# A vision-tower kernel: the scan's last product with its operands exchanged, attention scores in four row strips, a narrower gate product, and the image loaded ahead of the weights

## The diff under test

A.v is made with v stationary (128 tokens x 64 values) and A streaming, so that the result comes out already turned (values on the partitions). Its square is summed by a product with a 128x2 matrix of ones per head half; the inverse deviation is spread over the columns by ScalarE, turned by TensorE and multiplied in by VectorE. The attention's scores are made for the four head groups of an image at once, in four strips of 32 rows and into four banks, instead of two at a time. The gate's low-rank product (32 columns) and level 5 of the scan are laid over four strips of 32 columns. The x of the first unit is loaded first, half of the weights are loaded by ScalarE's queue, and half of the first window by it as well. The value product is cut in two parts (`value`, `sum`). The order of stages and their shifts are new.

```diff
+    (SCAN, "near1"), (DEPTH, "sum0"), (FRONT, "turn"), (SCAN, "level2"), (MIX, "shift"), (SCAN, "near2"), (DEPTH, "turn2"), (SCAN, "norm2"),
+    (MIX, "g0"), (MIX, "g1"), (DEPTH, "turn3"), (SCAN, "near3"), (SCAN, "level3"), (DEPTH, "value1"), (DEPTH, "sum1"), (MIX, "low"), (SCAN, "logit"),
+    (SCAN, "level4"), (DEPTH, "o_turn"), (DEPTH, "key"), (DEPTH, "y"), (DEPTH, "rank"), (SCAN, "near"), (SCAN, "near4"), (SCAN, "level5"),
+    (DEPTH, "slot"), (MIX, "add0"), (DEPTH, "scatter"), (MIX, "mus0"), (MIX, "add1"), (DEPTH, "gate"), (DEPTH, "pick"), (SCAN, "level6"),
+    (DEPTH, "select"), (SCAN, "keep"), (MIX, "mus1"), (DEPTH, "q"), (FRONT, "edge0"), (SCAN, "level7"), (FRONT, "edge1"), (FRONT, "gray"),
+    (DEPTH, "k"), (SCAN, "av0"), (SCAN, "av1"), (DEPTH, "under0"), (DEPTH, "score0"), (DEPTH, "under1"), (DEPTH, "soft0"), (DEPTH, "soft1"),
+    (MIX, "r"), (SCAN, "var"), (MIX, "mus4"), (DEPTH, "v"), (FRONT, "norm"), (MIX, "w1"), (DEPTH, "turn0"), (DEPTH, "turn1"), (SCAN, "o_turn"),
+    (MIX, "w2"), (MIX, "k"), (DEPTH, "score1"), (MIX, "add4"), (SCAN, "spread"), (DEPTH, "soft2"), (DEPTH, "soft3"), (DEPTH, "under2"),
+    (SCAN, "totals"), (SCAN, "out"), (DEPTH, "value0"), (DEPTH, "under3"), (SCAN, "diag"), (SCAN, "norm"), (SCAN, "level0"), (SCAN, "near0"),
+    (FRONT, "norm2"), (MIX, "v"), (SCAN, "level1"),
...
-FILLS |= {(DEPTH, f"score{m}"): [D_SCORE(n) for n in (2 * m, 2 * m + 1)] for m in range(PAIRS)}
+FILLS |= {(DEPTH, f"score{img}"): [D_SCORE(QG * img + g) for g in range(QG)] for img in range(IMG)}
...
-    (FRONT, "gray"): -1, (FRONT, "norm2"): 1, (FRONT, "turn"): 1, (MIX, "g0"): 1, (MIX, "g1"): 1, (MIX, "v"): 1, (SCAN, "logit"): 1,
-    (SCAN, "norm"): 1, (SCAN, "norm2"): 1, (SCAN, "spread"): -1, (DEPTH, "o_turn"): 1, (DEPTH, "scatter"): 1, (DEPTH, "score2"): 1,
-    (DEPTH, "score3"): 1, (DEPTH, "turn0"): 1, (DEPTH, "turn1"): 1, (DEPTH, "turn2"): 1, (DEPTH, "turn3"): 1, (DEPTH, "under2"): 1,
-    (DEPTH, "under3"): 1, (DEPTH, "value0"): 1, (DEPTH, "value1"): 1, (DEPTH, "y"): 1,
+    (FRONT, "gray"): -1, (FRONT, "turn"): 1, (MIX, "g0"): 1, (MIX, "g1"): 1, (SCAN, "diag"): -1, (SCAN, "level0"): -1, (SCAN, "level1"): -1,
+    (SCAN, "logit"): 1, (SCAN, "near0"): -1, (SCAN, "norm2"): 1, (SCAN, "spread"): -1, (SCAN, "totals"): -1, (DEPTH, "o_turn"): 1,
+    (DEPTH, "scatter"): 1, (DEPTH, "sum0"): 1, (DEPTH, "sum1"): 1, (DEPTH, "turn2"): 1, (DEPTH, "turn3"): 1, (DEPTH, "value1"): 1, (DEPTH, "y"): 1,
...
-        o_sq = oT
+        o_sq = o_n[:].rearrange("p j d -> p (j d)").rearrange("p (f n) -> p f n", f=FC)
...
@@ SyncE, GpSimd and ScalarE at the start @@
-                for b, at, r, row, n in WINDOW_MOVES:
-                    for img in range(IMG):
-                        first = gray[row:row + 1, img, r, 0:1]
-                        taps_of = bass.AP(tensor=first.tensor, offset=first.offset, ap=[[list(gray[:].ap[0])[0], n], [1, 3], [1, D]])
-                        sp.dma_start(window[3 * at:3 * (at + n), b, img], taps_of).then_inc(window_ready.sem, 16)
+                for img in range(1 if opens(u) else IMG):
+                    fill_window(sp, img)
...
-            for dst, name in CONST_LOADS:
+            load(Unit(None, 0, 0))
+            for dst, name in CONST_LOADS[0::2]:
                 sp.dma_start(dst, a[name]).then_inc(consts, 16)
-            load(Unit(None, 0, 0))
...
+            gray_stage(Unit(None, 0, 0))
+            pool.wait_ge(consts, ALL_CONSTS)
...
+            act.wait_ge(zeroed, PADS)
+            gray_stage(Unit(None, 0, 0))
+            for dst, name in CONST_LOADS[1::2]:
+                act.dma_start(dst, a[name]).then_inc(consts, 16)
+            act.wait_ge(*gray_ready.done(Unit(None, 0, 0)))
+            fill_window(act, 1)
...
@@ GpSimd @@
+                g.tensor_tensor(o_var[:, 1], o_var[:, 0], minus_half[:], ALU.pow).then_inc(o_rstd_ready.sem, 1)
...
@@ ScalarE @@
-                for f in range(FC):
-                    last = s.activation(low_g[f * R:(f + 1) * R], mix.bank(u, M_LOW(1))[0:R, :], ACT.Tanh)
+                for n in range(2):
+                    last = s.activation(low_g[:, n * N // 2:(n + 1) * N // 2], mix.bank(u, M_LOW(1))[n * FC * R:(n + 1) * FC * R, 0:N // 2], ACT.Tanh)
...
-                            last = s.activation(A[left, :, right], src[left].rearrange("p (n t) -> p n t", n=NT * NH), ACT.Copy)
+                            for t in range(2):
+                                part = src[STRIPS[2 * b + t], 0:IMG * NH * H].rearrange("p (i h q) -> p i h q", i=IMG, h=NH)
+                                last = s.activation(to[left, :, t, :, right], part, ACT.Copy)
...
-            def av(img):
-                def stage(u):
-                    act.wait_ge(*scan.filled(u, S_AV(img)))
-                    s.activation(o_sq[:, img], scan.bank(u, S_AV(img))[:], ACT.Square,
-                                 scale=DV ** -0.5).then_inc(o_sq_ready.sem, 1)
-                return stage
-
-            def scan_turn(u):
-                act.wait_ge(*o_sum_ready.done(u))
-                for f in range(FC):
-                    copy(u, scan, S_TR(f), oT[:, f], func=ACT.Identity, scale=half_gn_w(f), bias=half_gn_b(f))
+            def av(f):
+                def stage(u):
+                    act.wait_ge(*scan.filled(u, S_AV(f)))
+                    if exists(u, 1):
+                        act.wait_ge(*logit_ready.done(back(u, 1)))
+                    s.activation(o_sq[:, f], scan.bank(u, S_AV(f))[:], ACT.Square, scale=DV ** -0.5).then_inc(o_sq_ready.sem, 1)
+                    copy(u, scan, S_AV(f), oT[:, f], readers=[(scan, back(u, 1), S_OUT(IMG - 1))] if exists(u, 1) else [])
+                return stage
+
+            def var(u):
+                act.wait_ge(*o_rstd_ready.done(u))
+                s.activation(o_n[:].rearrange("p j (h d) -> p (j h) d", h=NH), view(o_var, NT * NH, [[1, NT * NH], [0, DV]]), ACT.Copy).then_inc(rstd_spread.sem, 1)
 
...
@@ VectorE @@
-            def av(img):
-                def stage(u):
-                    n = NT * NH // IMG
-                    at = slice(img * n, (img + 1) * n)
-                    dve.wait_ge(*o_sq_ready.done(u, img + 1))
-                    if exists(u, 1):
-                        dve.wait_ge(*o_rstd_ready.done(back(u, 1)))
-                    w.tensor_reduce(o_var[:, 0, at], o_sq[:, img].rearrange("p (n d) -> p n d", n=n), AX.X, ALU.add).then_inc(o_sum_ready.sem, 1)
-                return stage
-
-            def gnorm(img):
-                def stage(u):
-                    k, n = S_AV(img), NT * NH // IMG
-                    dve.wait_ge(*o_rstd_ready.done(u, img + 1))
-                    if exists(u, 1):
-                        dve.wait_ge(*logit_ready.done(back(u, 1)))
-                    w.tensor_tensor(o_n[:, 2 * img:2 * img + 2].rearrange("p j (h d) -> p (j h) d", h=NH), scan.bank(u, k)[:].rearrange("p (n d) -> p n d", d=DV),
-                                    view(o_var, 2 * NT * NH + img * n, [[1, n], [0, DV]]), ALU.mult).then_inc(scan.drain(u, k), 1)
-                return stage
+            def var(u):
+                dve.wait_ge(*scan.filled(u, S_VAR))
+                if exists(u, 1):
+                    dve.wait_ge(*o_rstd_ready.done(back(u, 1)))
+                w.tensor_scalar(o_var[:, 0], scan.bank(u, S_VAR)[:, 0:NT * NH], EPS, None, ALU.add).then_inc(scan.drain(u, S_VAR), 1)
 
             def scan_turn(u):
                 for f in range(FC):
+                    dve.wait_ge(*scan.drained(u, S_AV(f)))
+                    dve.wait_ge(*scan.filled(u, S_TR(f)))
+                    w.scalar_tensor_tensor(oT[:, f], oT[:, f], half_gn_w(f), scan.bank(u, S_TR(f))[:], ALU.mult, ALU.mult).then_inc(scan.drain(u, S_TR(f)), 1)
+                for f in range(FC):
                     wait_banks(dve, Slots.drained, (scan, u, S_TR(f)), (mix, u, M_G(f)))
-                    w.tensor_tensor(oT[:, f], oT[:, f], sel(u, g_silu)[:, f], ALU.mult).then_inc(oT_ready.sem, 1)
+                    w.scalar_tensor_tensor(oT[:, f], oT[:, f], half_gn_b(f), sel(u, g_silu)[:, f], ALU.add, ALU.mult).then_inc(oT_ready.sem, 1)
...
@@ TensorE @@
-                project(u, M_LOW(1), lambda f: w_x0[:, f, P:P + R], xp, R)
+                out = enter(u, mix, M_LOW(1))
+                for f in range(FC):
+                    for b, q in enumerate(STRIPS):
+                        half = slice(b // 2 * N // 2, (b // 2 + 1) * N // 2)
+                        last = mm(out[q, 0:N // 2], w_x0[:, f, P:P + R], xp[:, f, half], start=f == 0, stop=f == FC - 1)
+                last.then_inc(mix.fill(u, M_LOW(1)), 1)
...
-                                last = mm(out[b * width:b * width + BLK, j * cols:(j + 1) * cols], rk_u[:, 1, at:at + BLK], right, start=True, stop=True)
+                                q, n = (slice(b * width, b * width + BLK), j) if lv < MASKED else (STRIPS[2 * b + j % 2], j // 2)
```

(135 more changed lines are left out.)

12 lines of the change are left out of this document (4 added, 8 removed).

## What the kernel has to compute

```python
h = sum(|conv(gray(x), scharr)|) / 2                  # 256 x 256 for each image
# mixer, on layernorm(h): r, k, w, v, g = five projections of the input, each with its own shift mix (rank 32)
S_t = exp(w_t) * S_(t-1) + k_t v_t ;  o_t = r_t (S_(t-1) + u k_t v_t)      # 4 heads, keys of 32, values of 64
o = (o - mean(o)) * rsqrt(var(o) + 1e-5)              # over the 64 values of a head
h = h + ((o * gn_weight + gn_bias) * silu(g)) @ W_o.T
# attention, on layernorm(h): the 128 of 256 tokens with the largest gate, 16 heads of 16
o = softmax(q k / 4) v @ Wo ;  h[idx] += o * gate[idx]
```

## The kernel as it stood

| | before |
|---|---|
| median of 3 runs (lowest, highest) | 2237.73 us (2236.85, 2237.82) |
| profiled execution: its time, its span | 2238.2 us, 2236.4 us |
| TensorE (PE) busy | 2034.3 us, 91% |
| VectorE (DVE) busy | 1584.6 us, 71% |
| ScalarE (ACT) busy | 1481.2 us, 66% |
| GpSimd (POOL) busy | 1073.0 us, 48% |
| share of the chain of waits that is PE | 74% |
| granted TensorE clock, mean | 0.977 |
| first matmul starts | 58.0 us |
| first image's x: its six loads are issued | 12.3 to 16.0 us |

### Its profile

One profiled execution on the slowest core, in us unless ns is written; L12 is line 12 of the kernel. 1 busy time (PEld: TensorE's weight loads), 2 busy tenths in 40 slices (PEclk: granted clock), 3 DMA queues, 4 the chain that ended last, 5 costly groups with the idle time before them and its releaser, 6 DMA issues.

```text
span 2236.4 us, 78318 instructions
## 1 busy us (share of the span) xinstructions
PE 2034.3 (91%) x31104; PEld 1385.3 (62%) x31104; DVE 1584.6 (71%) x2949; ACT 1481.2 (66%) x3233; POOL 1073.0 (48%) x1072
## 2 busy tenths in 40 slices
PE   0578999999999999999999999999999999999987
PEld 0145666666666766666666666666666666666665
DVE  0267777777777767777777777877677787777762
ACT  0356667677666777666667766766776677676664
POOL 1366544555454455555445545445554444554320
PEclk9799999999999999999999999999999999999998
DMA  4222222221122221112222111222212122210000
GB/s 125 75 68 58 63 70 69 61 69 39 55 59 68 69 61 59 43 56 63 70 69 61 49 52 54 65 70 65 66 33 60 58 69 69 61 41 11 11 12 20
DMA packets 128901, 128.55 MB, mean 57 GB/s; under 512 B 9052, under 2 KB 127516, under 8 KB 128540
## 3 DMA queue, kind: packets, MB, share of 16 engines
q1 hardware_dynamic: 128540, 123.34, 18.5%
HBM read 53.44 MB, written 16.78 MB: 31 GB/s over the span
## 4 chain that ended last, share of the span: by engine, by line
PE 74%; issue 7%; ACT 5%; POOL 3%; DVE 3%; DVEq 0%; ACTq 0%; POOLq 0%
PE ring_psum L1083 14%; PE ring_psum L1071 8%; PE ring_psum L1169 5%; PE ring_psum L1063 5%; PE ring_psum L1268 5%; PE ring_psum L1200 4%; PE ring_psum L1235 4%; PE ring_psum L1255 4%; ACT E L769 3%; PE ring_psum L1102 3%; PE ring_psum L1295 3%; PE ring_psum L1286 3%; PE ring_psum L1226 3%; PE ring_psum L1154 3%; PE ring_psum L1183 3%
## 5 line engine op out<-in xcount | busy, mean ns | idle before, releaser
L526 POOL TENSOR_TENSOR mixed<-mixed,xT 128x512 f32<-128x512 f32 x320 | 433.1, 1386 | 347.1 <-DVE mixed L873 347.1
L873 DVE SCALAR_TENSOR_TENSOR mixed<-ring_psum,vecs,delta 128x512 f32<-128x512 f32 x320 | 218.9, 741 | 85.3 <-PE ring_psum L1102 85.0
L769 ACT ACTIVATE E<-ring_psum,peak 128x128 f32<-128x128 f32 x1024 | 270.5, 409 | 4.7 <-DVE peak L999 4.6
L906 DVE TENSOR_TENSOR r_heads<-r_heads,totals 128x1024 f32<-128x1024 f32 x192 | 261.6, 1363 | 0.0
L518 POOL TENSOR_TENSOR delta<-xT 128x1024 f32<-128x1024 f32 x32 | 60.7, 1898 | 335.8 <-ACT xT L576 335.8
L1063 PE MATMUL ring_psum<-window,band 102*32 102x512 f32 x1024 | 127.0, 616 | 66.3 <-DMA window<-gray 66.3
L999 DVE TENSOR_REDUCE peak<-ring_psum 128x4 f32<-128x512 f32 x256 | 159.9, 674 | 15.7 <-PE ring_psum L1268 15.7
L1169 PE MATMUL ring_psum<-r_heads,rk 128*32 128x64 f32 x5632 | 157.1, 232 | 10.0 <-DVE r_heads L906 7.4
L904 DVE TENSOR_TENSOR rk<-rk,totals 128x256 f32<-128x256 f32 x192 | 121.4, 632 | 61.0 <-PE ring_psum L1169 57.3
L836 DVE TENSOR_TENSOR h<-xn,h 128x512 f32<-128x512 f32 x64 | 92.5, 1445 | 95.0 <-ACT xn L576 95.0
L1169 PEld LDWEIGHTS ring_psum<-r_heads,rk 128*32 128x32 f32 x5632 | 118.0, 112 | 52.4 <-issue 40.5
(11 more groups left out here) (136 smaller groups left out, 4814.0 us busy)
## 6 DMA issues: line engine op xcount, KB each, us to landing
x_in<-in_x SPq DMA_DIRECT2D x192, 256.0 KB, 4.6
window<-gray SPq DMA_DIRECT2D x256, 102.0 KB
window<-gray SPq DMA_DIRECT2D x256, 99.0 KB
out_h<-h SPq DMA_DIRECT2D x64, 256.0 KB, 2.2
window<-gray SPq DMA_DIRECT2D x128, 3.0 KB
earlier<-in_earlier SPq DMA_DIRECT2D x1, 256.0 KB
w_v<-in_w_v SPq DMA_DIRECT2D x1, 256.0 KB
w_g<-in_w_g SPq DMA_DIRECT2D x1, 256.0 KB
```

The costliest lines, as they stand in the source:

```text
L526: g.tensor_tensor(m, m, sel(u, xT)[:, f, :, 1:T + 1], ALU.add).then_inc(mixed_ready.sem, 1)
L769: last = s.activation(E[n % 4][:, hh], depth.bank(u, k)[:, hh * C:(hh + 1) * C], ACT.Identity, scale=-1.0, bias=peak[:, n, hh:hh + 1])
L873: w.scalar_tensor_tensor(mixed[i % (NMIX - 1)][:, f], mix.bank(u, k)[:], x_bias(i, f), delta[:, f], ALU.add, ALU.mult).then_inc(mix.drain( ...
L906: w.tensor_tensor(r_right, r_right, view(t, at, [[0, NH], [2, blocks], [0, H]]), ALU.mult).then_inc(decayed.sem, 1)
```

## Forecast, written ahead of the run

TensorE was taken to bound the kernel, busy 2034 of 2236 us. Matmul terms of -120 us and -22 us at the start summed to -142; with 10 us given back, 2105 us was forecast, range 2060 to 2165.

## Timing with the edit

The edit cost 1.5% of the run time.

The changed kernel takes 2270.12 us (median of 4 runs, 2268.14 to 2272.91) against 2237.71 us: a ratio of 1.0153, 95% interval 1.0127 to 1.0179. It is slower, by 1.5%; 2105 us was predicted, with 2060 to 2165 as the range. The profiled execution took 2272.9 us, its span is 2271.0 us and the mean granted clock 0.965 (0.977 before).

The account below looks back on a forecast made before the run.

Parts of the forecast that it names:

- the sum of savings: Over all units, TensorE's matmul terms were claimed to add up to -120 us; with the start, -142 us.
- What the change takes from TensorE should therefore come off the end nearly in full.: Whole kernel: TensorE is busy 2034 of 2236 us with short waits, so its savings should shorten the run nearly fully.
- A.v: -52 us: Attention's A.v product: 156 us before, 104 us after at 68 ns for half as many columns, so -52 us.
- scores: Attention scores: 130.3 us in two strips, halved at best by four, some kept by weight loads or banks: -50 us.
- the ones product: New product in the attention: 2048 records of two columns at 15.9 ns each, +32 us.
- the two low-rank products of the gate together: Gate: only the narrow product was priced, 61.4 us going from one strip to four, -30 us.
- the levels: Scan: only level 5 was priced, 45.8 us going from two strips to four, -20 us.
- The start: -22 us: Before the first matmul at 58.0 us: loading x first and issuing on two queues, less remaining weight cost, saves 22 us.
- The x term: At the start: asking for x before the weights takes away about 12 us.
- The halved issuing: At the start: two queues issuing window copies take away half of the 20.95 us one queue needed.
- The strongest way to slower: Scores hold four of eight banks until ScalarE empties them; TensorE starving 5 us per unit gives about 2255 us; slower: 0.04.

## Looking back

### Why the prediction was wrong

A step is here the time between two consecutive output products of the attention, one per unit. The loop runs two units a turn, so that every second step holds the jump back to its top (a jump step); the others are plain.

The main cause of the measured outcome is the place of the loop's jump. The new order of stages ends with a dense level of the scan and begins with a dense value product, and TensorE stands still there for 4.58 and 2.98 us, where the kernel before lost 2.65 us; the granted clock then drops. The 11 steps with a jump take 72.44 us and not 67.10 us, +58.8 us in all, more than the 32.4 us by which the kernel became slower. Moved behind long matmuls, with the same work in the same cyclic sequence, the jump step took 65.34 us and the kernel 2197.8 us, 1.5% faster than the kernel before and not 1.5% slower.

That is still 93 us above the forecast of 2105 us, and outside its range. So the jump made the kernel slower, and the sum of savings was too large besides: TensorE's work fell by 1.84 us per unit and not by 3.75 (59 us in all, not 120), and its waits in the plain steps grew by 1.0 us per unit (33 us).

Step by step:

- **"What the change takes from TensorE should therefore come off the end nearly in full."** This failed first. The sum counted matmuls and had no term for the jump, although the trace of the kernel before shows it: every second step was 2.7 us longer than its neighbour. In the jump steps of the changed kernel TensorE idles 6.8 us more than in the plain ones and is busy 2.1 us longer. The granted clock is 1.000 in the plain steps and 0.93 to 0.95 in these; with the jump at the edge product, where ten of the 11 jump steps keep 1.000, those ten are busy as long as the plain ones to within 0.1 us. What the jump costs depends on what stands around it: 8.85 us per jump step as changed, 5.51 us with 3.7 us of long matmuls in front of it, 1.83 us with long work on both sides. The kernel before went from 2.69 to 5.70 us when its own jump was put between dense products.
- **The x traffic.** The new order also puts the loads of the next x at the jump. With these asked for some 20 us later the kernel took 2258.6 us, so the traffic is worth about 12 of the 72 us that separate the changed kernel from the one with the jump at the edge product. (Some 6 of the 72 may lie between the sessions: beside the latter the kernel before took 2231.92 us.)
- **A.v: -52 us was forecast, and about -8 came.** The old cost, 156 us, was the sum of two rows whose instructions alternate and overlap, so their common time was counted twice; the new one was priced at 104 us and holds 89. In a plain step the old product holds TensorE from 856.30 to 860.03 us less a gap of 0.70, 3.03 us; before:

```profile
856.30 0.74 PE L1183 MATMUL ring_psum<-v,A 128*32 128x64 f32 x40
856.86 0.29 PE L1185 MATMUL ring_psum<-v,A_far 128*32 128x64 f32 x8
...
858.67 0.59 PE L1183 MATMUL ring_psum<-v,A 128*32 128x64 f32 x28 [0.70 <-issue]
...
860.03 1.99 PE L1235 MATMUL ring_psum<-selT,f_q 128*128 128x256 f32 x8
```

  The new one holds it from 1003.89 to 1006.66, 2.77 us, in the changed kernel:

```profile
1003.89 0.66 PE L1192 MATMUL ring_psum<-A,v 128*64 128x128 f32 x8
...
1006.66 1.17 PE L1293 MATMUL ring_psum<-kT,q_par 32*128 32x128 f32 x32
```

  The Trainium skill (Perfetto Trace Analysis, Identifying the Most-Contended Engine) says that matmul busy time is a bad measure of how near TensorE is to its peak, because matmuls are pipelined. The trace agrees that it is a bad measure: the two rows, added up, showed 156 us for 32 x 3.03 = 97 us of TensorE's time.
- **The other products**, by the time from one matmul's start to the next, waits taken out, in the plain steps: scores -1.62 us per unit (-52 in all; -50 forecast), the ones product +0.68 (+22; +32), the two low-rank products of the gate together -0.33 (-11; -30, since the narrow one had overlapped with its neighbours), the levels -0.89 (-28; -20). With the value product (-0.43) and small rises elsewhere TensorE's work per plain step fell from 62.67 to 60.83 us: -1.84 us, half of the 3.75 us forecast.
- **Over half of that was given back** in the plain steps as well: TensorE's idle time there rose from 1.74 to 2.76 us, and the plain step fell by 0.8 us only. The largest piece is a wait of the second image's value product for its bank, which VectorE empties, 1.33 us per plain step; but the value product waited 1.01 us there before too. The largest rise is new: the scan's diagonal product waits 0.84 us per plain step for VectorE's oT, and did not wait in the plain steps before. Waits of TensorE, kernel before (total, times, longest, us):

```profile
PE ring_psum L1255 <- issue: 31.7, 25, 4.3
PE ring_psum L1138 <- DVE oT L888: 31.5, 13, 2.7
```

  Changed kernel:

```profile
PE ring_psum L1280 <- issue: 88.4, 25, 5.0
...
PE ring_psum L1280 <- DVE near L935: 31.4, 23, 1.6
PE ring_psum L1146 <- DVE oT L901: 25.6, 32, 1.5
```

  What either wait alone is worth wasn't tried.
- **The start: -22 us was forecast, -13 came at the first matmul (58.0 to 45.1 us) and -3 at the first output product.** The x term came: the copies begin at 17.3 and not at 30.4 us. The halved issuing didn't. Two queues issuing window copies at once took 14.70 and 17.69 us for ten each, where one queue had taken 20.95 us for all twenty; timeline of the changed kernel:

```profile
17.33 14.70 SPq L437 DMA_DIRECT2D window<-gray  x10
17.34 17.69 ACTq L437 DMA_DIRECT2D window<-gray  x10
...
45.11 6.10 PE L1066 MATMUL ring_psum<-window,band 102*32 102x512 f32 x32 [45.11 <-DMA window<-gray]
```

  Where the other 10 us, between the first matmul and the first output product, went wasn't tried.
- **The strongest way to slower** that was named, banks held by four scores at once, isn't what happened: it needed 5 us more of waiting per unit, and TensorE's idle time rose by 1.0 us per plain step; the changed scores themselves waited 3.3 us in the whole run.

That the gaps come from the jump is seen from the trace's records of the jump itself, TensorE's compare-and-branch. In the changed kernel it lasts 4.30 to 5.20 us at the 11 jumps (median 4.69), and 0.08 us the twelfth time, when the loop ends. Matmuls queued ahead of it still run for 0.4 us after it starts, and TensorE goes on 0.3 us after its end: the first gap is the branch less the work that hides it. With the jump one stage earlier, right behind the v projection, the branch is as long (4.49 to 5.06 us), but 3.6 us of it are hidden. With the jump at the edge product it lasts 3.28 to 3.59 us, and 2.1 us are hidden. With x asked for later it lasts 3.33 to 3.90 us: by the medians, 4.69 and 3.80 us, the x loads lengthen it by 0.9 us. In the kernel before, 3.7 us of queued matmuls hide the branch (3.32 to 3.88 us) to within 0.2 us, and its gap of 2.65 us has another cause: VectorE's first instruction comes 3.8 us behind VectorE's own branch, and TensorE waits for what VectorE then makes.

At each of the 11 jumps of the changed kernel a packet of 16.4 KB on one of the two instruction queues starts 1.9 to 2.6 us into the branch, and another 0.1 to 1.5 us into the second gap; TensorE goes on 2.3 to 2.9 us after this one starts. That TensorE waits there for the instructions in these packets is read from the times, not shown apart. The Trainium skill (Advanced Engine Details and Errata, ISA Cache) says that instructions come in lines of 16 KB, 256 instructions each. The trace agrees in the size on this queue, where 260 packets carried 4.26 MB, 16.4 KB each; on the other, 138 packets carried 1.13 MB, 8.2 KB each. The Trainium skill (Advanced Engine Details and Errata, Control Flow Timing) gives about 108 ns for a compare-and-branch. The trace has 0.08 us for TensorE's branch that is not taken, and 3.3 to 5.2 us for the one that is, so that figure doesn't hold for these jumps. How far ahead instructions are fetched, no run here shows.

### What to carry to other kernels

In a loop over a pipelined order of stages the place of the jump is a free choice, and here it was worth more (some 70 us) than all that the new products saved (59 us): put it behind matmuls that run long, in front of others that run long, and away from large loads. Compare the length of single steps, not the mean, so that a cost that comes once in a turn is seen. Price a packed product by the time until the next product starts; the busy times of rows whose instructions alternate may not be added up.

### What the runs showed of the hardware

- TensorE's compare-and-branch lasted 3.3 to 5.2 us at every jump back of every run, and 0.08 us where the loop ended. Queued matmuls ran on meanwhile, 0.2 to 3.7 us of them, so that the first gap at the jumps shown was 1.4 to 4.6 us. A second of 2.5 to 3.6 us came where a dense value product (some 16 ns per matmul record) followed soon.
- VectorE's first instruction came 3.8 us behind its own branch in the kernel before, and 0.2 us behind it in the changed one.
- The granted clock answered to the gaps: 0.65 of 2.4 GHz in 9 us at the jump of the changed kernel and 0.82 in the 11 us after, in which TensorE was never idle; over the run 0.965 with the jump between dense stages and 0.984 with it between long ones.
- 1.5 MB of x loads at the jump made the jump steps 1.6 us longer (72.44 against 70.87 us), and TensorE's branch 0.9 us longer (4.69 against 3.80 us, medians).
- The scores in four strips of 32 rows took 2.21 us per unit against 3.83 us in two, 1.7 times as fast, at the same 2048 records.
